# Three expert feed-forward stages written as one block each, with shared experts inside the routing

## The diff under test

The two blocks of a stage become one. The shared steps use plain fp32 matmuls on unsplit values and stand between the operations of the selection: `fill(part)` issues their VectorE product. The selection's best two of a group come from a tree of maxima and minima, mask and product are one operation, and in `l3m` the counts accumulate in PSUM. Weights are stored, and read back for the first pair, by batch. The routed sums close with the last real product of each batch, and turn back one by one. The first expert weights are fetched during the layer norm. In `l0m` the input is added on VectorE.

```diff
+        begun = [(wslot[s][:, :], A[f"{name}_pairs"][s:s + 1, :, :].rearrange("a p c -> (a p) c"), arrived[s])
+                 for s in range(SLOTS)]
+        layernorm(nc, T, T.X[:, :, :], T.LNX[:, :, :], T.LNT[:, :], loads, loaded, begun=begun)
...
+                stored(0)
+                stored(1)
+                first(0)
+                stored(2)
+                first(1)
+                stored(3)
+                first(2)
+                first(3)
+                for s in range(1, SLOTS):
+                    fetch_cw(s, 0)
...
+                def shared_up(g):
+                    e, blk = divmod(g, B)
+                    x = T.LNT[:, blk * S:(blk + 1) * S]
+                    if g >= AHEAD:
+                        pe.wait_ge(hidden, g - AHEAD + 1)
+                    nc.tensor.matmul(gbank[g % AHEAD][:, :], shared[:, e, 0:P], x, start=True, stop=True)
+                    nc.tensor.matmul(ubank[g % AHEAD][:, :], shared[:, e, P:2 * P], x, start=True, stop=True).then_inc(up_done, 1)
+                def shared_down(g):
+                    e, blk = divmod(g, B)
+                    pe.wait_ge(hidden, g + 1)
+                    nc.tensor.matmul(acc[blk][:, :], shared[:, e, 2 * P:3 * P], hid[:, g % 4, :], start=(e == 0), stop=False)\
+                        .then_inc(down_done, 1)
...
+                for g in range(PRE):
+                    shared_up(g)
+                    if g == 1:
+                        pe.wait_ge(scored, 1)
+                    if g:
+                        shared_down(g - 1)
+                shared_down(PRE - 1)
                 if counted:
+                    flat = T.mask[:, :, :].rearrange("p t e -> p (t e)")
                     pe.wait_ge(T.chosen, 1)
-                    for i in range(2):
-                        nc.tensor.matmul(T.bank[2 + i][:, :], tri[:, i, :], mask[:, :, :].rearrange("p t e -> p (t e)"),
-                                         start=True, stop=True).then_inc(T.counts, 1)
+                    nc.tensor.matmul(T.count_bank[:, :], tri_round[:, 0:P], flat, start=True, stop=False)
+                    for t in range(1, NT):
+                        last = nc.tensor.matmul(T.count_bank[:, t * E:], tri_round[:, P:2 * P], flat[:, 0:(NT - t) * E],
+                                                start=False, stop=(t == NT - 1))
+                    last.then_inc(T.counts, 1)
...
+                for h in range(STEPS):
+                    up(h)
+                    if h >= DLAG:
+                        down(h - DLAG)
+                down(STEPS - 4)
+                down(STEPS - 3)
+                turn_back(0)
+                down(STEPS - 2)
+                turn_back(1)
+                down(STEPS - 1)
+                turn_back(2)
+                turn_back(3)
...
-                for blk in range(BLK):
-                    nc.tensor.matmul(acc[blk][:, :], closing[:, :], T.LNT[:, blk * S:(blk + 1) * S], start=False,
-                                     stop=True).then_inc(closed, 1)
...
+def top_two(nc, link, rt, V, out):
+    groups, n = V.shape[1], V.shape[2]
+    half = n // 2
+    hi, lo = rt.sb(f"hi{half}", [P, groups, half]), rt.sb(f"lo{half}", [P, groups, half])
+    nc.vector.tensor_tensor(hi, V[:, :, 0:half], V[:, :, half:n], ALU.max)
+    link(nc.vector.tensor_tensor(lo, V[:, :, 0:half], V[:, :, half:n], ALU.min))
+    while half > 1:
+        half = half // 2
+        a, b = slice(0, half), slice(half, 2 * half)
+        top, less, more, second = (rt.sb(f"{m}{half}", [P, groups, half]) for m in ("top", "less", "more", "second"))
+        nc.vector.tensor_tensor(top, hi[:, :, a], hi[:, :, b], ALU.max)
+        nc.vector.tensor_tensor(less, hi[:, :, a], hi[:, :, b], ALU.min)
+        link(nc.vector.tensor_tensor(more, lo[:, :, a], lo[:, :, b], ALU.max))
+        link(nc.vector.tensor_tensor(second, less, more, ALU.max))
+        hi, lo = top, second
+    link(nc.vector.tensor_tensor(out, hi[:, :, 0], lo[:, :, 0], ALU.add))
...
-    link(nc.vector.tensor_copy(V[:, :, :], sfc[:, :, :]))
-    link(nc.vector.tensor_reduce(best[:, :], Vg, axis=AX, op=ALU.max))
-    pick_max(nc, link, Vg, rev[:, 64 - n:64], m[:, :], groups(c[:, :]), groups(O[:, :]))
-    link(nc.vector.tensor_reduce(m[:, :], Vg, axis=AX, op=ALU.max))
-    link(nc.vector.tensor_tensor(flat_gs, best[:, :], m[:, :], ALU.add))
+    top_two(nc, link, rt, groups(sfc), flat_gs)
+    fill(0)
...
+def chosen_scores(nc, link, V, score, cw):
+    link(nc.vector.scalar_tensor_tensor(cw[:, :, :], V, -2.0 * BIG, score[:, :, :], ALU.is_lt, ALU.mult))
...
 def l1_moe(nc, T, A):
+        fill = fill_parts(shared_product, (2, 1, 1, 1, 1, 1))
+        V = top_groups_then_experts(nc, T, rt, link, score, T.router_bias, NG=8, TG=4, K=8, fill=fill)
+        chosen_scores(nc, link, V, score, cw)
+        shared_product()
+        normalized(nc, rt, link, cw, 1.0, 1e-20, False)
```

More of the change, by code:

```diff
@@ L870, in expert_ffn @@
         w_low = w_high if half_weights else [st.sem(f"w_low{i}") for i in range(SLOTS)]
[L871 to L879, removed]
+        cw_here = [st.sem(f"cw_here{i}") for i in range(SLOTS)]
+        cw_first = [st.sem(f"cw_first{c}") for c in range(B)]
+        cw_stored = [st.sem(f"cw_stored{c}") for c in range(B)]
+        loaded, widened, x_high, x_low, logits, scored, routed, cw_turned, cw_taken = (
+            st.sem(n) for n in ("loaded", "widened", "x_high", "x_low", "logits", "scored", "routed", "cw_turned", "cw_taken"))
+        up_done, gated, multiplied, hidden, hid_high, hid_low, down_done = (
+            st.sem(n) for n in ("up_done", "gated", "multiplied", "hidden", "hid_high", "hid_low", "down_done"))
+        taken, turned_back, closed = st.sem("taken"), st.sem("turned_back"), st.sem("closed")
         loads = [(router[:, :], A[f"{name}_router"]), (bias[:, :], A[f"{name}_bias"]),
@@ L971, in expert_ffn @@
[L971 to L979, removed]
@@ L980, in expert_ffn @@
-        taken, turned_back, closed = st.sem("taken"), st.sem("turned_back"), st.sem("closed")
-        closing = T.ident if add_input else T.zeros
-        acc = T.bank[0:BLK]
-        gbank, ubank = T.bank[4:6], T.bank[6:8]
[L987 to L993, removed]
-            for n in range(DLAG, DLAG + PER):
-                step(TURNS - 1, n, True)
@@ L997, in split_at @@
-        def split_at(n, last):
-            for s in range(SLOTS - 1):
-                if n == (s + 1) * BLK + DLAG + 2 and not last:
-                    return s, 1
-            return (SLOTS - 1, 0) if n == DLAG + 2 else None
-        def halves(n):
-            if n < 0:
-                e = (n + PRE) // BLK
-                return shared_hi[:, e, :], None if half_weights else shared_lo[:, e, :]
-            s = n // BLK % SLOTS
-            return w_hi[s][:, :], None if half_weights else w_lo[s][:, :]
+            tri = st.sb("tri", [P, 2 * P])
@@ new lines, in expert_ffn @@
+            tri_round = st.sb("tri_round", [P, 2 * P], F32R)
+            T.mask = st.sb("mask", [P, NT, E], F32R)
+            T.chosen, T.counts, T.count_bank = st.sem("chosen"), st.sem("counts"), T.bank[5]
+            loads.append((tri[:, :], A["tri"]))
+        T.router_bias = bias
+        weights = nc.dram_tensor(f"{name}_weights", (E, N), F32, kind="Internal").ap()
+        acc = T.bank[0:B]
+        gbank, ubank = T.bank[4:6], T.bank[6:8]
+        turn_banks = (T.bank[4], T.bank[6], T.bank[5], T.bank[7])
@@ new lines, in expert_ffn, with place, split_at @@
+        AHEAD = 1 if counted else 2
+        per_bank = 512 // E if E > 32 else NT
+        begun = [(wslot[s][:, :], A[f"{name}_pairs"][s:s + 1, :, :].rearrange("a p c -> (a p) c"), arrived[s])
+                 for s in range(SLOTS)]
+        layernorm(nc, T, T.X[:, :, :], T.LNX[:, :, :], T.LNT[:, :], loads, loaded, begun=begun)
+        def place(h):
+            return h // B // SLOTS, h // B % SLOTS, h % B
+        def split_at(h):
+            if h == DLAG + 2:
+                return SLOTS - 1, 0
+            for s in range(SLOTS):
+                turn, rest = divmod(h - (s + 1) * B - DLAG - 2, SLOTS * B)
+                if rest == 0 and 0 <= turn < TURNS - 1:
+                    return s, turn + 1
+            return None
@@ L1059, in _ @@
-                steps(step)
-                for blk in range(BLK):
-                    nc.tensor.matmul(acc[blk][:, :], closing[:, :], T.LNT[:, blk * S:(blk + 1) * S], start=False,
-                                     stop=True).then_inc(closed, 1)
-                for c in range(B):
+                def shared_up(g):
[5 more added lines that the diff above has]
+                    nc.tensor.matmul(ubank[g % AHEAD][:, :], shared[:, e, P:2 * P], x, start=True, stop=True).then_inc(up_done, 1)
@@ L1064, in _, with down, turn_back @@
+                def down(h):
+                    _, s, blk = place(h)
+                    w = (w_hi[s], None if half_weights else w_lo[s])
+                    pe.wait_ge(hid_high, h + 1)
```

(135 more changed lines are left out.)

348 lines of the change are left out of this document (117 added, 231 removed).

## The program it belongs to

```python
def _L1_ffn_ref(x, router_w, e_bias, gate_w, up_w, down_w, sh_gate_w, sh_up_w, sh_down_w):
    scores = jax.nn.sigmoid(xf @ router_w.T)
    sb = scores + e_bias
    grp = jax.lax.top_k(sb.reshape(S, G, epg), K // TG)[0].sum(-1)   # best two of each group
    gidx = jax.lax.top_k(grp, TG)[1]                                 # best groups
    masked = jnp.where(emask, sb, -jnp.inf)
    topk_idx = jax.lax.top_k(masked, K)[1]
    w = jnp.take_along_axis(scores, topk_idx, axis=1)
    w = w / (w.sum(-1, keepdims=True) + 1e-20)
    shared = jax.nn.silu(xf @ sh_gate_w) * (xf @ sh_up_w) @ sh_down_w
    # every chosen expert: silu(x @ gate) * (x @ up) @ down, times w, summed per token
    return (shared + routed).reshape(Bq, Tq, Cq)
```

## Where the time went without the edit

| what | value |
|---|---|
| time, median of 3 | 2507.43 us |
| the profiled execution, its time | 2507.67 us |
| its span in the trace | 2505.9 us |
| PE busy, share | 2146.2 us, 86% |
| DVE busy, share | 1755.1 us, 70% |
| ACT busy, share | 1224.1 us, 49% |
| POOL busy, share | 1198.4 us, 48% |
| `l0m`, first router matmul to last sum into X, from the timeline | 330.8 to about 450.5 us |
| `l1m`, the same | 593.6 to about 934.4 us |
| `l3m`, the same | 2338.7 to 2501.4 us |

### Its profile

One profiled execution on the slowest core, in us unless ns is written; L12 is line 12 of the kernel. 1 busy time (PEld: TensorE's weight loads), 2 busy tenths in 40 slices (PEclk: granted clock), 3 DMA queues, 4 the chain that ended last, 5 costly groups with the idle time before them and its releaser, 6 DMA issues. The chain is left out here.

```text
span 2505.9 us, 38032 instructions
## 1 busy us (share of the span) xinstructions
PE 2146.2 (86%) x12870; PEld 1498.8 (60%) x12870; DVE 1755.1 (70%) x3678; ACT 1224.1 (49%) x2525; POOL 1198.4 (48%) x1368
## 2 busy tenths in 40 slices
PE   6998759674899987576999999999999976879697
PEld 3666548454688865364666666666666645558554
DVE  5778658555588874666777778677766764469498
ACT  6887536222466653142454544444444433444465
POOL 5331028001599960016776667667666600014298
PEclk8999869865899998677999999999999987889799
DMA  1000024000566720012244433333433331000273
GB/s 48 2 2 2 7 61 105 7 6 20 119 154 150 157 60 19 1 54 50 69 82 96 88 97 89 86 92 81 99 91 77 75 76 39 1 1 1 54 173 94
DMA packets 62985, 161.92 MB, mean 65 GB/s; under 512 B 7563, under 2 KB 18572, under 8 KB 55001
## 3 DMA queue, kind: packets, MB, share of 16 engines
q1 hardware_dynamic: 62792, 159.50, 27.8%
HBM read 156.46 MB, written 3.01 MB: 64 GB/s over the span
## 5 line engine op out<-in xcount | busy, mean ns | idle before, releaser
L2252 PE MATMUL bank<-l2h_og,l2h_wo 128*128 128x512 f32 x512 | 260.4, 593 | 2.0 <-DVE LNT L2513 1.6
L1107 POOL TENSOR_TENSOR l1m_hid_lo<-l1m_hid,l1m_hid_hi 128x512 fp32r<-128x512 f32 x136 | 221.9, 1650 | 61.4 <-ACT l1m_hid_hi L1084 60.8
L2362 ACT ACTIVATE l2h_pr<-twin,l2h_nmx 128x512 f32<-128x512 f32 x256 | 176.0, 688 | 152.1 <-PE bank L2241 105.2
L2354 ACT ACTIVATE l2h_prT<-bank 128x512 f32<-128x512 f32 x256 | 151.6, 592 | 195.5 <-PE bank L2241 195.5
L2516 DVE TENSOR_REDUCE l2h_nmx<-twin 128x2 f32<-128x1024 f32 x128 | 156.2, 1220 | 91.1 <-PE twin L2230 91.0
L2591 POOL TENSOR_TENSOR l2h_vs<-l2h_vg 128x256 f32<-128x256 f32 x256 | 192.9, 754 | 20.3 <-DVE l2h_vg L2489 20.3
L2489 DVE TENSOR_TENSOR l2h_vg<-bank,l2h_gv 128x512 f32<-128x512 f32 x256 | 175.1, 684 | 34.4 <-POOL l2h_vs L2591 20.9
L2501 DVE TENSOR_TENSOR l2h_og<-bank,l2h_gt 128x512 f32<-128x512 f32 x256 | 173.3, 680 | 5.3 <-PE bank L2252 2.7
L1980 POOL TENSOR_TENSOR l3x_pr<-l3x_pr,l3x_rs 128x1232 f32<-128x1232 f32 x16 | 35.9, 2249 | 277.3 <-DVE l3x_rs L2001 277.3
L2586 POOL TENSOR_TENSOR l2h_plain<-l2h_plain,l2h_rotated 128x512 f32<-128x512 f32 x64 | 82.5, 1288 | 171.2 <-DVE l2h_rotated L2482 171.2
L2241 PE MATMUL bank<-ident,l2h_pr 128*128 128x128 f32 x1024 | 160.8, 279 | 0.0
(11 more groups left out here) (644 smaller groups left out, 5969.6 us busy)
## 6 DMA issues: line engine op xcount, KB each, us to landing
l2h_gt<-l2m_gate_rows SPq DMA_DIRECT2D x128, 512.0 KB, 7.4
l1m_c<-l1m_weights SPq DMA_DIRECT2D x64, 512.0 KB, 6.5
l3m_c<-l3m_weights SPq DMA_DIRECT2D x32, 512.0 KB, 6.4
l0m_c<-l0m_weights SPq DMA_DIRECT2D x16, 512.0 KB, 6.5
l1m_w<-in_l1m_pairs SPq DMA_DIRECT2D x32, 192.0 KB, 6.4
l2h_fresh<-in_l2m_wqkv SPq DMA_DIRECT2D x8, 768.0 KB, 5.1
l2h_wo<-in_l2m_wo SPq DMA_DIRECT2D x8, 512.0 KB, 3.8
l0m_w<-in_l0m_pairs SPq DMA_DIRECT2D x8, 192.0 KB, 4.8
```

What stands on the lines that cost most here:

```text
L1107: nc.gpsimd.tensor_tensor(hid_lo[:, at, :], hid[:, (n + PRE) % 4, :], hid_hi[:, at, :], ALU.subtract)\
L2252: nc.tensor.matmul(ybank[:, :], wo[s][:, e, :], og[:, e % 4, :], start=(e == 0), stop=(e == E - 1))\
L2354: nc.scalar.activation(prT[:, j // 2 % 2, h, :, j % 2 * P:(j % 2 + 1) * P], tbank[:, :].rearrange("p (c q) -> p c q", c=TPB), ACT.Copy).th ...
L2362: nc.scalar.activation(pr[:, h, :], sbank[:, h, :], ACT.Exp, bias=nmx[:, k % 2, h:h + 1], accum_out=rs[:, g % 2, t, h:h + 1]).then_inc(exp ...
```

## Forecast, written ahead of the run

PE was taken to bound the routed steps in l1m, GpSimd those in l3m. Gains of 26 and 4.5, 13 and 4.5, 3 and 4 us sum to 55, less 5, giving 2457 us, range 2440 to 2476.

## Measured

Run time went down by 1.5%.

The changed kernel takes 2466.73 us (median of four, 2461.88 to 2473.67) against 2507.11 us: a ratio of 0.9845, 95% interval 0.9831 to 0.9859, or 40.4 us less. The forecast was 2457 us, in a range of 2440 to 2476.

The account below looks back on a forecast made before the run.

Parts of the forecast that it names:

- The start of the routed steps: Routed steps begin earlier: l1m near 634 instead of 660, 26 us saved; l0m 13 us; l3m only about 3 us.
- such losses: Whole kernel: 5 us taken off the 55 us sum for cold-clock stretches and starts that wait for transfers.
- The ends of the stages: Tails lose 3.4 us closing products and overlap turning back: about 4.5 us gained in l1m and l0m, 4 in l3m.
- The selection: l1m: eight shared products need 21 to 41 us, clock rises, transposes again near 630; l3m selection 5 to 9 us longer.
- the first wait: l1m: the first hidden value waits for a store and a read by batch, so routed steps effectively begin near 634.
- The opposite case: l0m and l1m: steady step 2.45 us instead of 2.05 over 160 steps costs 64 us, about 2517; slower 0.03.
- The tree's price: l1m selection on VectorE: the tree replaces 12.6 us of work by about 4.7.

## Looking back

### Why the prediction was right in direction and 10 us too low

The change gains 40.4 us (2507.11 to 2466.73) because it shortens the path at three places around the routed steps; these steps themselves did not change (in the 64-expert stage 1109 matmuls in 251.6 us, 0.227 us each, as before). Each place was priced by putting it back alone: the shared steps inside the selection 13.5 us, the tree for a group's best two 13.8 us, the end of each stage by batch 16.1 us. With all three put back at once the kernel took 2504.77 us, the same as before (ratio 0.9995, 0.9974 to 1.0016). The main cause is therefore not the hiding of the shared steps alone, which is the most visible edit. The rest of the change adds nothing as a whole, since its parts cancel: the shared steps in plain fp32, run as one chain behind the selection, take 20.8 us more over the three stages (first shared matmul to first routed product) than the split form of the kernel before, and the shorter ways elsewhere give about as much back.

The forecast of 2457 us was nearer than its terms. The start of the routed steps was put at 42 us and gave 25.0, 17 us less; 5 us had been taken off for such losses, and the ends gave 3.5 us more than their 13. So errors of opposite sign met.

Point by point:

- **The ends of the stages** were forecast at 4.5, 4.5 and 4 us and gave 6.1, 6.1 and 4.3: the closing products are gone, and the sums' way into X starts before the last down product is done, as the forecast said. Right, a little small.
- **The selection.** The forecast was that the shared products need 21 to 41 us of PE, that the clock would rise under them, and that the transposes would start near the old place. They start 34.7 us after the router's start instead of 38.2 in the 64-expert stage (1.7 of these 3.5 us come from the unchanged router matmuls and the clock they got), 25.2 instead of 25.0 in the 16-expert stage, and 5.8 us later in the last stage (forecast 5 to 9; 3.5 to 3.7 us in three other traces with the same code there). In the 64-expert stage the shared products ran for 27.7 us, and the granted clock over router and selection was 0.90, where it had been 0.50. Right.
- **The start of the routed steps** is the term that was mis-sized. The forecast let the first product stand for the start of the steady loop and put it 26 us earlier in the 64-expert stage, 13 us in the 16-expert stage and 3 us in the last. The first routed product on VectorE did come 23.6, 9.7 and 3.3 us earlier, 36.7 of the 42 us. But the steps behind it lost 3.1, 4.8 and 3.8 us, 11.7 in all, so that at the last down product 20.6, 5.0 and -0.5 us were left. In the 64-expert stage VectorE waited 7.6 us for the first weights to be stored and read back, then 3.3 us for the second pair's, and PE ran dry and fell to the lower clock (0.58 from 626 to 630 us); in the last stage VectorE waited 9.8 us for transfers. With the first two pairs' weights read from memory that was ready (other values, so a measurement only), the kernel took 2443.62 us, 23.1 us less, and all three stages gained (5.5, 4.7 and 9.6 us by one trace each); its first eight routed products took 15.1 us in the 16-expert stage, 14.5 in the 64-expert stage and 12.9 in the last, where the change had 20.0, 18.8 and 18.4. So the loss behind the first product is these transfers. The forecast named the first wait. The second, for rows whose reads are issued only after four stores and eight small reads, was in no term of its own, only in the 5 us taken off for starts that wait for transfers and for the clock.
- **Why it was so easily missed.** In the kernel before, the shared steps ran between the start of the weights' reads and their use: in the 64-expert stage from 640.5 to about 657 us. VectorE had no wait for a transfer there. Moving this work into the selection laid the transfers open. With the shared steps put behind the selection again, VectorE again had no such wait, and the stage with 16 experts lost only 1.3 us and the last one took 2.4 us less (its selection varies by 2.3 us between traces of the same code); only the stage with eight shared products lost, 14.7 us. With one store and whole rows in place of the transfers by batch, the changed kernel took 2475.79 us, 9.1 us more; what the batches are worth when the shared steps cover them was not tried by itself. The Trainium skill says that each DMA carries a fixed part of about 2 us whatever its size (DMA: Bandwidth & Descriptors, "Anatomy of one DMA — SWDGE (gpsimd) path"). That agrees here for small transfers, though the queue is another: the 32 KB stores of the 16-expert stage landed after 1.6 to 2.6 us, and the one 128 KB store before it after 2.5. A dependent store and read pay it one after the other: in that stage a median of 2.0 us for the stores and 2.9 for the 128 KB reads behind them. The 512 KB reads of the next pairs took 10.3 us there, several at a time.
- **The opposite case**, a steady step stretched to 2.45 us, did not come: it took 2.04 us, as before.
- **The tree's price** was forecast as 7.9 us of VectorE work in the 64-expert stage. Its real price depends on PE. By one trace, putting the old way back cost 0.2 us in the 16-expert stage, where PE was still busy at the lower clock with the first two shared products, and 10.7 us in the 64-expert stage, where 7.6 us more of VectorE work left PE idle for 9.9 us; its clock then was 0.56, and VectorE waited 4.4 us for a gate.

What stays open: how fast the kernel is with the shared steps behind the selection in their old split form (an estimate from rows gives about 2462 us, no slower than the change: 2480.25 us as measured with the plain fp32 form behind the selection, less the 18.5 us that this form takes more than the split one), and whether a different spread of the shared products, some in the selection and the rest behind it, would keep both gains. Neither was tried. Nor was each remaining part of the change (one block, early fetch, counts in PSUM, merged mask) priced alone.

### What to carry to other kernels

When work is moved out of a gap, look at what else ran under it: an off-path transfer that it covered comes onto the path. Price the move by what the path still waits for afterwards, not by the length of the work moved: here 16 products of 2.6 us were worth 13.5 us, not 41. When work changes its form along with its place, price the two apart: the plain fp32 form cost 18.5 us more than the split one once it was not hidden. A chain that passes between two engines in turn (a product, a matmul, a gate) can lose more than the length of a late start: 7.6 us more of work ahead of it cost 10.7 us here, with PE idle for 9.9 us and then at a granted clock of 0.56. The Trainium skill advises to issue a DMA early, compute, and wait late (DMA: Bandwidth & Descriptors, "Rules for kernel authors"). The trace agrees: the first eight routed products of the last stage took 18.4 us, and 12.9 us with the shared steps run behind the store, while the weights were on their way.

### What the runs showed of the hardware

- PE was busy all the time and stayed at the lower clock. In the kernel before it was busy for 6.00 of 6 us in the router matmuls of `l1m`, with a granted clock of 0.50, here the first line; the second line is the changed kernel from 597 to 603 us, in the shared matmuls, at 1.00 with 5.53 of 6 us busy:

```profile
594.00:600.00 6.00, 6.00 (x30) 6.00 (x30) 0.00 (x0) 2.85 (x5) 5.02 (x4) 0.50 0.46 134
```

```profile
597.00:603.00 6.00, 5.53 (x13) 2.58 (x14) 4.11 (x41) 1.11 (x3) 1.00 (x1) 1.00 0.00 0
```

- In the changed kernel's trace the same router matmuls of `l1m` took 5.3 instead of 7.1 us, with a granted clock of 0.57 from 585 to 590 us; in `l0m` they took 6.98 us both times. Their code is the same in both kernels, so 1 to 2 us of a single trace's difference in a stage can come from the clock alone.
- The selection of `l3m` shows the same. About 11 us after the router's start the granted clock was 0.60 in the changed kernel (first line) and 1.00 in a kernel that differs from it only in `l0m` and `l1m`, with the old way to a group's best two (second line); there the transposes started 26.2 us after the router's start instead of 28.5:

```profile
2308.00:2314.00 6.00, 4.83 (x6) 1.85 (x6) 3.95 (x35) 0.60 (x1) 0.00 (x0) 0.60 0.00 1
```

```profile
2320.00:2326.00 6.00, 4.88 (x11) 2.12 (x12) 4.04 (x35) 0.62 (x2) 0.00 (x0) 1.00 0.00 1
```

- An fp32 matmul of 128x128 by 128x512 took 0.86 us from start to start at a granted clock of 1.00 (two records, from 601 to 609 us in the changed kernel), one of the split form's three 0.227 us. So the split product of three costs PE less time than the plain one.
- Two traces of the same untouched stretch (from `l1m` to `l3m`) differ by 5.7 us. A comparison of whole spans would have credited this to the change.
